# A graph layer in two stages: gathers run 12 chunks ahead of the scatters, and the dense stage deals its work out anew between GpSimd and VectorE

## The chip, the cores and the metric

The kernel runs on one core of a Trainium2 chip. The metric is the time of one execution on the device in microseconds (us), lower is better. The core has five engines that each work through their own list of instructions in order: TensorE (PE, matrix products into PSUM), VectorE (DVE), ScalarE (ACT), GpSimd (POOL) and SyncE (SP, which here only issues DMA transfers). Engines wait for each other through semaphores. A wait blocks everything behind it on its engine.

## The reference, cut to what matters

```python
# 100000 nodes with 48 features, 25000 edges (src, dst), sorted by dst
gate  = silu(edge_attr @ W1.T + b1) @ W2.T + b2
gate += sum(emb[z[src]] * (emb[z[dst]] @ adaptW.T), -1, keepdims=True)
cw    = where(dist < 6, 0.5 * (cos(pi * dist / 6) + 1), 0)
mj    = node_mult[dst]
msg   = gate * x[dst] * (cw * mj)[:, None]
agg   = segment_sum(msg, src) / clip(segment_sum(mj, src), 1e-8)[:, None]
y     = layernorm(x + agg) * gamma + beta
out   = layernorm(x + y)
```

## The kernel before

The **edge stage** takes the edges in 49 chunks of 512, each as 4 groups of 128. For each group GpSimd issues one gather of table rows (line 404: 48 features, the multiplier and the type of the destination node) and one scatter with addition (line 418) of 128 rows of 49 numbers into `sums`, a table in HBM with one row for each node. Rows of a scatter that name one node twice are first added up within the chunk: VectorE's `compare` (line 701) builds masks of equal sources, TensorE's `group` (lines 902 to 904) multiplies the masks with the messages, ScalarE's `evacuate` (line 535) copies the result to `agg`, and the rows that were added into another get a row outside the table as their index (`idx`, line 745). Before the change this is done in pairs of groups, so two scatters may go out together, and the next two wait until they have landed (`s_sc`). GpSimd's turn on chunk c is two gathers, two scatters of chunk c-4, two gathers, two scatters; the gathers fill a ring of 4 chunks, and a buffer is free when its chunk's message is done (`s_msg`). The last 4 chunks have scatters only.

The rest of a chunk's work stands between: VectorE's `partner` (677), TensorE's `spread` (847), ScalarE's `one_hot` (506, 510), the products `layer1`, `pairs`, `layer2` and `lookup` (857, 866, 876, 889), VectorE's `select` (684), ScalarE's `gates` (526), VectorE's message. SyncE loads `src_row` and the edge attributes of chunks to come, and one piece of x in each turn, so that x lies in SBUF (`xc`, its mean taken off) when the edge stage ends.

Ahead of the first chunk, 28 transfers of 686 KB clear `sums`. ScalarE issues them (line 467), between its other loads, and after them it computes the cosine (line 487) on which VectorE's set-up waits. The first scatter waits for all of them (`s_zero`).

The **dense stage** takes the nodes in 46 pieces of 17 rows on each of 128 partitions (816 numbers). All engines run `turns`: in turn n each engine does its step of another piece, so six turns lie between a piece's first step and its last. Before the change, in turn n: VectorE's maximum `rm` and reciprocal `rt` of piece n's totals (801, 811); GpSimd's agg/tot of piece n (454); VectorE's addition of `xc` for piece n-1 (820), ScalarE's square (599); VectorE's sum of squares (783), ScalarE's root (574), VectorE's reciprocal (795) and GpSimd's product (446, and 2 rows of 17 on VectorE, 805) for piece n-2; GpSimd's product with gamma for piece n-3 (442); VectorE's sum `vsum` (777), TensorE's sum of beta, x, y and minus the mean in PSUM (937 to 947), ScalarE's square (590) for piece n-4; VectorE's sum (789), root (583), reciprocal (816) and its share of the last product (824, rows 14 to 16) for piece n-5; ScalarE's share of that product (562, rows 0 to 13) for piece n-6, after which `s_o` counts up.

SyncE brings the sums of a piece in two transfers (`fetch`, 327) and stores the result (`store`, 332) from one list in program order. It is not touched by the change:

```python
first = TRAIL + 2              # TRAIL = 7
for k in range(first):
    fetch(k, k)
    if k >= TRAIL:
        store(k - TRAIL, k - TRAIL)
...
        fetch(i * TRING + (first + k), first + k)
        store(i * TRING + (first + k - TRAIL), first + k - TRAIL)
```

`store(k)` waits for `s_o` and `s_op` of piece k, `fetch(k)` for the buffer of piece k-4 (`s_t`).

Of the kernel before, what the change touches and what calls it, by code (L numbers as in the profile page):

```python
# [32 lines left out]
assert (NCH - PEEL) % RING == 0  # L33
# [4 lines left out]
LOADS = 11  # L38
# [31 lines left out]
OA, OB, OC = 7, 11, 14  # L70
UA = 15
# [4 lines left out]
def gnn_resnorm(nc, x, table, src_row, cols, src_col, weight, attr, z_rows, z_before, w1, b1, w2, emb_t, adapt_t,  # L76
# [3 lines left out]
    with ctx:  # L80
# [10 lines left out]
        xc = sb("xc", [P, XJ, H], F32)  # L91

# [11 lines left out]
        def carve3(j, k, dt=F32, parts=P):  # L104
# [5 lines left out]
        clear = carve(CLEAR_J * S)  # L110
        over = at[0]
        mask = [carve(2 * 3 * P) for _ in range(2)]
# [16 lines left out]
        col = [carve(C, I32) for _ in range(RING)]  # L129
        tg = [carve3(C, W) for _ in range(RING)]  # L130
# [4 lines left out]
        agg = [carve3(C, S) for _ in range(2)]  # L135
        wj_a, wb_a = carve(C), carve(C)
        cnt, moved, adapt, z2 = carve(C), carve(C), carve(C), carve(C)
        picked = carve3(C, NZ, BF16)
        found = carve3(C, ZW, BF16)
        msum = carve3(C, 1)  # L140
        xsum = carve3(2 * CJ, 1)
        srci = carve(NT, I32)
        srcf, trash, cw, zcol = carve(NT), carve(NT), carve(NT), carve(NT)
        zdiff = carve3(ZK, ZW, BF16)
        tri = carve(2 * P)
# [9 lines left out]
        embs, vts = carve(NZ, parts=G), carve(NZ, parts=G)  # L155
        adps = carve(G, parts=G)
        pair = [carve(NZ, BF16, parts=NZ) for _ in range(3)]
        prest = carve(NZ, parts=NZ)
# [3 lines left out]
        agg_t = [carve3(CJ, S) for _ in range(TRING)]  # L162
        y_t = [carve3(CJ, H) for _ in range(TRING)]
        z_t = [carve3(CJ, H) for _ in range(TRING)]
        sq1 = carve3(CJ, H)
        sq2 = carve3(CJ, H)
# [4 lines left out]
        eps = sb("eps", [P, 1], F32)  # L171
        identf = sb("identf", [P, P], F32)
# [3 lines left out]
        rm = sb("rm", [P, CJ, 1], F32)  # L176
        rt = [sb(f"rt{n}", [P, CJ, 1], F32) for n in range(2)]
        ss = [sb(f"ss{n}", [P, CJ, 1], F32) for n in range(2)]
        sd = [sb(f"sd{n}", [P, CJ, 1], F32) for n in range(2)]
        rs1 = [sb(f"rs1_{n}", [P, CJ, 1], F32) for n in range(2)]  # L180
        rs2 = [sb(f"rs2_{n}", [P, CJ, 1], F32) for n in range(TRING)]
# [9 lines left out]
        p_z = ps  # L191

# [6 lines left out]
        s_col = [sem(f"s_col{r}") for r in range(RING)]  # L199
        s_row = [sem(f"s_row{r}") for r in range(RING)]  # L200
        s_tg = [sem(f"s_tg{r}") for r in range(RING)]
# [39 lines left out]
        s_rm, s_rt, s_t, s_y, s_q1, s_s1, s_d1, s_r1, s_u, s_v, s_vs, s_pv, s_z, s_q2, s_s2, s_d2, s_r2, s_o, s_op, s_ud = (  # L241
            sem(n) for n in ("s_rm", "s_rt", "s_t", "s_y", "s_q1", "s_s1", "s_d1", "s_r1", "s_u", "s_v", "s_vs",
                             "s_pv", "s_z", "s_q2", "s_s2", "s_d2", "s_r2", "s_o", "s_op", "s_ud"))

        block = ctx.enter_context(nc.Block())

        def chunks(eng, body, start=PEEL, end=NCH):

            for c in range(start):
                body(c, c)  # L250
            assert start >= PEEL - 1 and (end - start) % RING == 0
            with eng.Fori(0, (end - start) // RING) as i:
                for k in range(RING):
                    body(i * RING + (start + k), start + k)

# [13 lines left out]
        def turns(eng, body):  # L269

            for n in range(TPEEL):
                body(n, n, lambda lag, n=n: n >= lag)
            with eng.Fori(0, (NST - TPEEL) // TRING) as i:
                for k in range(TRING):
                    body(i * TRING + (TPEEL + k), TPEEL + k, lambda lag: True)
            for n in range(NST, NST + LAST):
                body(n, n, lambda lag, n=n: n - lag < NST)
# [3 lines left out]
        def _(sp):  # L283
# [4 lines left out]
            def load(m, f, ahead=True):  # L288

                if ahead:  # L290
# [170 lines left out]
        def _(act):  # L461
# [11 lines left out]
            for n in range(2):  # L473
                zero(n)
# [535 lines left out]
```

## Time and profile before

| | |
|---|---|
| time, median of 3 runs | 1006.74 us (1006.56 to 1006.96) |
| profiled execution, first to last instruction | 1006.5 us |
| GpSimd busy | 776.6 us (77%) |
| TensorE busy | 635.6 us (63%) |
| VectorE busy | 629.5 us (63%) |
| ScalarE busy | 497.8 us (49%) |
| bytes moved by DMA | 105.91 MB, mean 105 GB/s |

Busy shares are averages over the set-up, the edge stage (up to about 727 us) and the dense stage; each has its own limit and has to be read by itself. The span is the time between the first and the last instruction; the profiled execution was as long as the timed runs.

### The profile page before, as it was taken

The numbers are of one execution on the slowest core, as the hardware profiler recorded it, in microseconds if no ns is written. First come the engines' busy times: TensorE is split into PE (matmuls) and PEld (weight loads), VectorE is DVE, ScalarE is ACT, GpSimd is POOL, SyncE is SP. The second block draws the span as 40 slices with busy tenths as digits, with TensorE's granted clock in tenths as the row PEclk, the third lists the DMA queues.
The fourth block names the chain that finished last, engine by engine and source line by source line (L and its number), as shares of the span: only waits on it lengthen the run. The fifth ranks groups of instructions, "written<-read, shape, count | busy, mean of one in ns | idle before, by whom it ended". The sixth has DMA issues, their size and how long they took to land.

```text
span 1006.5 us, 14862 instructions
## 1 busy us (share of the span) xinstructions
PE 635.6 (63%) x3098; PEld 482.2 (48%) x3098; DVE 629.5 (63%) x2213; ACT 497.8 (49%) x1466; POOL 776.6 (77%) x551
## 2 busy tenths in 40 slices
PE   0057665666567766666666666654048888888885
PEld 0046665555556656555555666553024444444442
DVE  1155555555555555555555555544089999999995
ACT  0046444434344444433434444431038888888888
POOL 7006777777777777777777787775499999999993
PEclk9997556665666556655666565666579999999998
DMA  9954333444444444444344443321234444444432
GB/s 319 414 199 106 65 65 68 76 76 76 76 77 76 76 65 66 69 74 76 76 76 76 76 76 71 66 14 8 31 113 133 136 165 137 161 142 163 139 133 99
DMA packets 84977, 105.91 MB, mean 105 GB/s; under 512 B 44242, under 2 KB 63074, under 8 KB 84962
## 3 DMA queue, kind: packets, MB, share of 16 engines
q1 hardware_dynamic: 45168, 74.98, 24.7%
q0 software_dynamic: 34496, 9.96, 13.6%
q10 hardware_dynamic: 5298, 20.81, 5.2%
q8 instruction: 4, 0.07, 0.0%
q14 instruction: 11, 0.09, 0.0%
HBM read 61.92 MB, written 43.79 MB: 105 GB/s over the span
## 4 chain that ended last, share of the span: by engine, by line
issue 36%; POOL 27%; DMA 15%; DVE 12%; ACT 3%; PE 2%; POOLq 1%; DVEq 0%; SPq 0%; ACTq 0%
POOL sums L418 16%; DMA sums<-arena 15%; POOL arena L404 11%; DVE vsum L777 3%; DVE ss L789 2%; DVE arena L820 1%; DVE arena L824 1%; DVE rs L795 1%; ACT arena L562 1%; DVE rt L811 1%; DVE rs L816 1%; PE ps L947 0%; DVE rm L801 0%; PE ps L889 0%; DMA arena<-sums 0%
## 5 line engine op out<-in xcount | busy, mean ns | idle before, releaser
L418 POOL DMA_INDIRECT sums<-arena x196 | 318.2, 1624 | 99.3 <-issue 60.8
L404 POOL DMA_INDIRECT arena<-in_table,arena x196 | 195.6, 998 | 105.5 <-issue 97.6
L506 ACT ACTIVATE arena<-ps,arena 128x512 bf16<-128x512 f32 x49 | 33.6, 687 | 315.8 <-PE ps L847 313.5
L677 DVE CAST arena<-arena 128x4 bf16<-128x4 int32 x49 | 10.8, 220 | 247.9 <-DMA arena<-in_table,arena 247.0
L847 PE MATMUL ps<-arena 128*128 128x128 bf16 x196 | 29.5, 305 | 209.3 <-DVE arena L677 209.3
L562 ACT ACTIVATE arena<-ps,rs 128x48 f32<-128x48 f32 x644 | 141.1, 340 | 0.0
L499 ACT ACTIVATE arena<-arena 128x512 bf16<-128x512 int32 x196 | 130.6, 727 | 11.3 <-issue 11.3
L889 PE MATMUL ps<-arena 128*128 128x196 bf16 x784 | 127.2, 350 | 0.2
L847 PEld LDWEIGHTS ps<-arena 128*128 128x128 bf16 x196 | 17.2, 131 | 223.4 <-DVE arena L677 165.9
L889 PEld LDWEIGHTS ps<-arena 128*128 128x128 bf16 x784 | 110.3, 143 | 8.2 <-issue 0.5
L454 POOL TENSOR_TENSOR arena<-arena,rt 128x816 f32<-128x816 f32 x46 | 105.6, 2295 | 5.7 <-DVE rt L811 5.7
L942 PE MATMUL ps<-arena,identf 128*128 128x480 f32 (+1 forms) x184 | 72.0, 514 | 44.8 <-POOL arena L442 44.8
L947 PE MATMUL ps<-vsum,mean_w 128*128 128x480 f32 (+1 forms) x184 | 73.9, 524 | 38.9 <-DVE vsum L777 38.9
L442 POOL TENSOR_TENSOR arena<-arena,gam 128x816 f32<-128x816 f32 x46 | 88.3, 1920 | 0.2
L820 DVE TENSOR_TENSOR arena<-arena,xc 128x816 f32<-128x816 f32 x46 | 86.0, 1870 | 0.0
L684 DVE SCALAR_TENSOR_TENSOR arena<-arena,ps 128x196 bf16<-128x196 f32 x196 | 74.0, 414 | 12.1 <-PE ps L889 9.5
L526 ACT ACTIVATE arena<-ps,arena 128x48 f32<-128x48 f32 x196 | 60.6, 389 | 37.1 <-issue 31.6
L938 PE MATMUL ps<-xc,identf 128*128 (+2 forms) x184 | 78.7, 513 | 0.0
L599 ACT ACTIVATE arena<-arena 128x816 f32<-128x816 f32 x46 | 40.6, 884 | 73.4 <-DVE arena L820 73.4
L701 DVE SCALAR_TENSOR_TENSOR arena<-arena 128x128 f32<-128x128 int32 x196 | 74.0, 414 | 0.2 <-issue 0.2
L942 PEld LDWEIGHTS ps<-arena,identf 128*128 128x128 f32 x184 | 35.2, 192 | 74.3 <-issue 65.9
L446 POOL TENSOR_TENSOR arena<-arena,rs 128x720 f32<-128x720 f32 x46 | 68.4, 1487 | 2.9 <-DVE rs L795 2.9
(111 smaller groups left out, 1415.7 us busy)
## 6 DMA issues: line engine op xcount, KB each, us to landing
sums<-arena ACTq DMA_DIRECT2D x28, 686.0 KB, 13.0
out<-arena SPq DMA_DIRECT2D x45, 408.0 KB, 2.6
xc<-in_x SPq DMA_DIRECT2D x44, 408.0 KB, 4.4
arena<-in_src_row SPq DMA_DIRECT2D x49, 256.0 KB, 3.4
arena<-sums SPq DMA_DIRECT2D x45, 220.5 KB, 2.8
arena<-sums SPq DMA_DIRECT2D x45, 196.0 KB, 2.8
arena<-in_attr SPq DMA_DIRECT2D x49, 80.0 KB, 4.0
arena<-in_table,arena POOLq DMA_INDIRECT x196, 2.5
```

Source lines behind the costliest of these rows:

```text
L404: pool.indirect_dma_start(tg[r][:, t, :], None, table, bass.IndirectOffsetOnAxis(ap=col[r][:, t:t + 1], axis=0)).then_inc(s_tg[r], 16)
L418: pool.indirect_dma_start(sums, bass.IndirectOffsetOnAxis(ap=idx[r][:, t:t + 1], axis=0), agg[q][:, t, :], None, compute_op=ALU.add).then_ ...
L442: nc.gpsimd.tensor_tensor(y_t[q], y_t[q], gam[:, :, :].broadcast_to([P, CJ, H]), ALU.mult).then_inc(s_v, 1)
L454: nc.gpsimd.tensor_tensor(y_t[q], agg_t[q][:, :, 0:H], rt[f % 2][:, :, :].broadcast_to([P, CJ, H]), ALU.mult).then_inc(s_t, 1)
L499: last = nc.scalar.activation(above[f % 2][:, k, :], row[f % RING], ACT.Sign, bias=edge[:, k:k + 1])
L562: last = nc.scalar.activation(z_t[q][:, j, :], row_z(q, j, j + 1)[:, 0, :], ACT.Copy, scale=rs2[q][:, j, :])
L684: last = V.scalar_tensor_tensor(found[:, t, :], nodes[:, :], zcol[:, bass.ds(c * C + t, 1)], p_look[g][:, b * ZW:(b + 1) * ZW], ALU.is_equ ...
L701: last = V.scalar_tensor_tensor(mask[q][:, g * 3 * P + b * P:g * 3 * P + b * P + (b + 1) * P], row[r][:, 2 * g * P:(2 * g + b + 1) * P], s ...
L820: V.tensor_tensor(y_t[q], y_t[q], xc[:, bass.ds(k * CJ, CJ), :], ALU.add).then_inc(s_y, 1)
L889: last = mm(p_look[g][:, b * ZW:(b + 1) * ZW], above[f % 2][:, k, t * P:(t + 1) * P], zdiff[:, k, :], start=(k == 0), stop=(k == ZK - 1))
L938: mm(row_z(q, a, b), identf[:, :], xc[:, bass.ds(k * CJ + a, b - a), :], start=False, stop=False)
L942: last = mm(row_z(q, a, b), identf[:, :], y_t[q][:, a:b, :], start=False, stop=False)
```

## The change

- **Scatters by chunks.** Masks and group sums now run over all 4 groups of a chunk (10 blocks of 128 x 128 for 6), so the 4 scatters of a chunk go out together, and one wait stands ahead of them. `agg` has 3 buffers.
- **Gathers ahead.** All indices are loaded once (`cols`), the gathers fill a ring of 12 chunks (48 gathers) ahead of the first scatter, and the other 148 are dealt out behind the scatters of the first 45 chunks.
- **Clears on SyncE.** 14 transfers of twice the size, behind all set-up loads; ScalarE issues none, so its cosine follows its loads. The zeros and some set-up arrays lie in a part of `xc` that x fills last.
- **No loops in the edge stage**; in the dense stage a loop body of 12 turns for 4.
- **Dense stage.** GpSimd: the addition of `xc` (piece n-1), gamma for rows 0 to 11 (n-3), the whole product with 1/sd (n-2). VectorE: agg/tot with 1/tot read from PSUM (`p_rt`), gamma for rows 12 to 16 from PSUM (`p_gam`), rows 12 to 16 of the last product. The maximum and reciprocal of the totals are taken for two pieces at once in even turns, at the head of VectorE's turn. The two sums of squares, the two roots and the two reciprocals of a turn become one each, twice as wide. ScalarE keeps rows 0 to 11 of the last product, and its root's table is loaded ahead of the stage. The sums in PSUM have a ring of 3 for 4.

The core of the diff:

```diff
+TG = 12
+AHEAD = 12
+TAIL = 4
+ARING = 3
...
+            sp.wait_ge(s_clear, 2)
+            sp.wait_ge(s_w, 16 * LOADS)
+            sp.wait_ge(s_src, 16)
+            for n in range(2):
+                sp.dma_start(sums_p[:, n * CLEAR_J * S:(n + 1) * CLEAR_J * S], clear).then_inc(s_zero, 16)
+            for c in range(2, RING):
+                load(c)
+            for n in range(2, CLEARS):
+                sp.dma_start(sums_p[:, n * CLEAR_J * S:(n + 1) * CLEAR_J * S], clear).then_inc(s_zero, 16)
...
+            def scatter(c):
+
+                r, q = c % RING, c % ARING
+                pool.wait_ge(s_ev, c + 1)
+                pool.wait_ge(s_idx, c + 1)
+                if c == 0:
+                    pool.wait_ge(s_zero, 16 * CLEARS)
+                else:
+                    pool.wait_ge(s_sc, c * 16 * C)
                 pool.sem_inc(s_pool, 1)
...
+                for t in range(C):
                     pool.indirect_dma_start(sums, bass.IndirectOffsetOnAxis(ap=idx[r][:, t:t + 1], axis=0),
                                             agg[q][:, t, :], None, compute_op=ALU.add).then_inc(s_sc, 16)
...
+            first = AHEAD * C
+            for g in range(first):
+                gather(g)
+            spread = NCH - TAIL
+            for c in range(NCH):
+                scatter(c)
+                if c < spread:
+                    for g in range(first + (NT - first) * c // spread, first + (NT - first) * (c + 1) // spread):
+                        gather(g)
```

GpSimd's turn of the dense stage:

```diff
             def turn_t(n, f, on):
+                if on(1):
...
+                    nc.gpsimd.tensor_tensor(y_t[q], y_t[q], xc[:, bass.ds(k * CJ, CJ), :], ALU.add).then_inc(s_y, 1)
                 if on(3):
...
+                    nc.gpsimd.tensor_tensor(y_t[q][:, 0:GA, :], y_t[q][:, 0:GA, :], gam[:, :, :].broadcast_to([P, GA, H]),
+                                            ALU.mult).then_inc(s_v, 1)
                 if on(2):
...
+                    pool.wait_ge(s_rs, n - 1)
+                    nc.gpsimd.tensor_tensor(y_t[q], y_t[q], rs[f % 2][:, 0:CJ, :].broadcast_to([P, CJ, H]),
                                             ALU.mult).then_inc(s_u, 1)
```

ScalarE's turn of the dense stage:

```diff
             def turn_t(n, f, on):
                 if on(6):
+                    act.wait_ge(s_rs, n - 2)
+                    act.wait_ge(s_out[(f - 6) % TRING], nth(n - 6, f - 6, TRING, 16))
+                    act.wait_ge(s_op, n - 5)
+                    scaled(f - 6, (f - 1) % 2, 0, OA)
+                if on(2) or on(5):
+                    a, b = 0 if on(2) else CJ, 2 * CJ if on(5) else CJ
+                    act.wait_ge(s_ss, n - 1)
...
+                    nc.scalar.activation(sd[:, a:b, :], ss[:, a:b, :], ACT.Sqrt, scale=1.0 / H, bias=eps[:, :]).then_inc(s_sd, 1)
                 if on(6):
+                    scaled(f - 6, (f - 1) % 2, OA, OC).then_inc(s_o, 1)
```

VectorE's turn of the dense stage:

```diff
             def turn_t(n, f, on):
+                if on(0) and f % 2 == 0:
+                    r, h = f % TRING, f // 2 % 2
+                    for i in range(2):
+                        dve.wait_ge(s_agg[r + i], nth(n, f, TRING, 32))
...
+                    V.tensor_scalar(p_rm, agg_all[:, r * CJ:(r + 2) * CJ, H:S], TOT_MIN, None, ALU.max).then_inc(s_rm, 2)
+                    dve.wait_ge(s_rm, n + 2)
...
+                    V.reciprocal(p_rt[h], p_rm).then_inc(s_rt, 2)
                 if on(4):
...
                     V.reduce_sum(vsum[h][:, :, :], y_t[q], axis=AX_X).then_inc(s_vs, 1)
+                if on(2) or on(5):
...
+                    V.reduce_sum(ss[:, a:b, :], sq[:, a:b, :], axis=AX_X).then_inc(s_ss, 1)
                 if on(0):
+                    q, h, i = f % TRING, f // 2 % 2, f % 2
+                    dve.wait_ge(s_rt, n + 1)
...
+                    V.tensor_tensor(y_t[q], agg_t[q][:, :, 0:H],
+                                    p_rt[h][:, i * CJ:(i + 1) * CJ, :].broadcast_to([P, CJ, H]), ALU.mult).then_inc(s_t, 1)
+                if on(2) or on(5):
...
+                    V.reciprocal(rs[f % 2][:, a:b, :], sd[:, a:b, :]).then_inc(s_rs, 1)
+                if on(3):
...
+                    V.tensor_tensor(y_t[q][:, GA:CJ, :], y_t[q][:, GA:CJ, :], p_gam.broadcast_to([P, CJ - GA, H]),
+                                    ALU.mult).then_inc(s_vd, 1)
```

## Rows read from the trace of the kernel before

**Rows 1.** Windows: busy of PE, PEld, DVE, ACT, POOL; clock, DMA share, GB/s.

```profile
0.00:50.00 50.00, 0.60 (x2) 0.18 (x2) 6.46 (x23) 1.65 (x2) 20.91 (x37) 1.00 0.97 366
...
150.00:600.00 450.00, 291.32 (x1699) 262.89 (x1698) 251.11 (x1191) 189.37 (x408) 355.93 (x273) 0.60 0.43 73
...
800.00:950.00 150.00, 125.81 (x376) 62.83 (x376) 150.00 (x270) 128.23 (x513) 150.00 (x81) 1.00 0.46 152
```

**Rows 2.** Costliest groups of the page, GpSimd: busy, mean ns | idle before.

```profile
L418 POOL DMA_INDIRECT sums<-arena x196 | 318.2, 1624 | 99.3 <-issue 60.8
L404 POOL DMA_INDIRECT arena<-in_table,arena x196 | 195.6, 998 | 105.5 <-issue 97.6
```

**Rows 3.** Timeline of GpSimd: start, us, line; idle before, and its releaser.

```profile
6.33 1.15 POOL L404 DMA_INDIRECT arena<-in_table,arena  x1 [0.19 <-issue]
...
25.55 0.95 POOL L404 DMA_INDIRECT arena<-in_table,arena  x1 [0.30 <-issue]
...
79.65 1.62 POOL L418 DMA_INDIRECT sums<-arena  x1 [4.71 <-DVE arena L745]
...
679.07 1.54 POOL L418 DMA_INDIRECT sums<-arena  x1 [2.62 <-DMA sums<-arena]
...
723.36 1.54 POOL L418 DMA_INDIRECT sums<-arena  x1 [0.30 <-issue]
```

**Rows 4.** Timeline of VectorE in the set-up.

```profile
16.74 0.26 DVE L620 TENSOR_SCALAR arena<-arena 128x196 f32<-128x196 f32 x1 [15.32 <-DMA bet<-in_beta]
...
46.26 0.26 DVE L633 TENSOR_SCALAR arena<-arena 128x196 f32<-128x196 f32 x1 [26.56 <-ACT arena L487]
```

**Rows 5.** Timeline of TensorE over one turn of the edge stage.

```profile
395.87 0.50 PE L902 MATMUL ps<-arena 128*128 128x49 f32 x2
...
398.30 1.40 PE L866 MATMUL ps<-arena 119*128 119x119 bf16 x12
...
407.71 0.61 PE L847 MATMUL ps<-arena 128*128 128x128 bf16 x4 [4.39 <-DVE arena L677]
```

**Rows 6.** Groups of instructions by line, 700 to 960 us: busy, mean ns.

```profile
L442 POOL TENSOR_TENSOR arena<-arena,gam 128x816 f32<-128x816 f32 x40 | 76.2, 1906 | 0.0
...
L446 POOL TENSOR_TENSOR arena<-arena,rs 128x720 f32<-128x720 f32 x41 | 61.1, 1489 | 1.5 <-DVE rs L795 1.5
L783 DVE TENSOR_REDUCE ss<-arena 128x17 f32<-128x816 f32 x41 | 40.6, 990 | 2.0 <-ACT arena L599 1.9
...
L824 DVE TENSOR_TENSOR arena<-ps,rs 128x144 f32<-128x144 f32 x37 | 10.9, 294 | 0.0
```

**Rows 7.** Timeline at the head of the dense stage.

```profile
726.50 19.54 SPq L327 DMA_DIRECT2D arena<-sums  x16
...
731.63 0.18 DVE L801 TENSOR_SCALAR rm<-arena 128x17 f32<-128x17 f32 x1 [1.60 <-DMA arena<-sums]
...
740.73 0.80 DVE L801 TENSOR_SCALAR rm<-arena 128x17 f32<-128x17 f32 x1
```

**Rows 8.** Timeline of one turn of the dense stage.

```profile
850.33 0.99 DVE L777 TENSOR_REDUCE vsum<-arena 128x17 f32<-128x816 f32 x1
...
851.24 0.99 DVE L783 TENSOR_REDUCE ss<-arena 128x17 f32<-128x816 f32 x1
...
852.30 0.35 ACT L574 ACTIVATE sd<-ss,eps 128x17 f32<-128x17 f32 x1
...
852.50 0.91 ACT L562 ACTIVATE arena<-ps,rs 128x48 f32<-128x48 f32 x4
```

**Rows 9.** Timeline of SyncE: one store and the fetch behind it.

```profile
849.57 0.36 SPq L332 DMA_DIRECT2D out<-arena  x1
850.13 0.86 SPq L327 DMA_DIRECT2D arena<-sums  x2
```

**Rows 10.** Line 327 from 780 to 960 us: what its transfers took.

```profile
DMA to landing us min/median/max: 2.5/2.8/3.1
```

**Rows 11.** Timeline at the tail: VectorE's `vsum` of the first turn without a new piece.

```profile
984.64 0.99 DVE L777 TENSOR_REDUCE vsum<-arena 128x17 f32<-128x816 f32 x1
```

More of the change, by code:

```diff
@@ L62 @@
 XLOOP = (NCH - PEEL) * CJ
+CLEAR_ROW = 700
+SETUP_ROW = 680
+FREE_PIECE = SETUP_ROW // CJ
 SET_PHASE = 10
@@ L191, in gnn_resnorm @@
         p_z = ps
+        p_gam = ps[ZRING][:, 0, 64:64 + H].rearrange("p (j k) -> p j k", j=1)
+        p_rm = ps[ZRING][:, 0, 128:128 + 2 * CJ].rearrange("p (j k) -> p j k", k=1)
+        p_rt = [ps[ZRING][:, n, 0:2 * CJ].rearrange("p (j k) -> p j k", k=1) for n in range(2)]
         s_w = sem("s_w")
@@ L240, in gnn_resnorm @@
         s_out = [sem(f"s_out{q}") for q in range(TRING)]
-        s_rm, s_rt, s_t, s_y, s_q1, s_s1, s_d1, s_r1, s_u, s_v, s_vs, s_pv, s_z, s_q2, s_s2, s_d2, s_r2, s_o, s_op, s_ud = (
-            sem(n) for n in ("s_rm", "s_rt", "s_t", "s_y", "s_q1", "s_s1", "s_d1", "s_r1", "s_u", "s_v", "s_vs",
-                             "s_pv", "s_z", "s_q2", "s_s2", "s_d2", "s_r2", "s_o", "s_op", "s_ud"))
+        s_rm, s_rt, s_t, s_y, s_q1, s_q2, s_ss, s_sd, s_rs, s_u, s_v, s_vs, s_pv, s_z, s_o, s_op = (
+            sem(n) for n in ("s_rm", "s_rt", "s_t", "s_y", "s_q1", "s_q2", "s_ss", "s_sd", "s_rs", "s_u", "s_v", "s_vs",
+                             "s_pv", "s_z", "s_o", "s_op"))
+        s_gam, s_vd = sem("s_gam"), sem("s_vd")
         block = ctx.enter_context(nc.Block())
[L247 to L254, printed above, removed]
         def nth(c, first, ring, each):
@@ new lines, in _ @@
+            sums_p = sums.rearrange("(p j) c -> p (j c)", p=P)
+            sp.dma_start(cols[:, :], dst_col).then_inc(s_col, 16)
+            sp.dma_start(srci[:, :], src_col).then_inc(s_src, 16)
+            for c in range(2):
+                load(c)
[4 more added lines that the diff above has]
+                sp.dma_start(sums_p[:, n * CLEAR_J * S:(n + 1) * CLEAR_J * S], clear).then_inc(s_zero, 16)
@@ L759, in _ @@
             partner(0, 0)
-            chunks(dve, chunk, PEEL - 1, NCH - 1)
+            for c in range(NCH - 1):
+                chunk(c, c)
             chunk(NCH - 1, NCH - 1, more=False)
@@ L923, in _ @@
             lookup(0, 0)
-            chunks(pe, turn, PEEL - 1, NCH - 1)
+            for c in range(NCH - 1):
+                turn(c, c)
             turn(NCH - 1, NCH - 1, more=False)
```

377 lines of the change are left out of this document (154 added, 223 removed).

## The prediction

> **What bounds the kernel now.** I read the windows by stage first, since the page's shares mix stages with different limits. In the edge stage (150 to 600 us) [rows 1] no engine is full, and GpSimd is the busiest at 355.93 of 450 us. Its busy time leaves out what lies between its instructions, so the page's groups come next [rows 2]: a scatter takes 1.624 us, a gather 0.998, and the timeline shows 0.30 us ahead of each even when nothing is late [rows 3]. A chunk of four and four is therefore 4 x 1.924 + 4 x 1.298 = 12.89 us of GpSimd. TensorE's turn agrees from the other side: its idle time of 4.39 us goes back to VectorE's `partner` (line 677), which by the code waits for a chunk's gathers [rows 5]. So the edge stage is GpSimd's issue of indirect transfers. All of it is 196 x 1.924 + 196 x 1.298 = 631.5 us; it lasts from 6.33 to 723.36 + 1.54 = 724.9 us [rows 3]. The other 87 us are the reader's first find: after 16 gathers the ring is full at 26.5 us and GpSimd has next to nothing to issue until 79.65, because ScalarE issues the clears and VectorE's set-up waits 26.56 us for its cosine [rows 3, 4]; and at the end each pair waits for the pair before to land, 2.62 us where 0.30 would do [rows 3].
>
> In the dense stage (800 to 950 us) [rows 1] VectorE and GpSimd are both busy 150.00 of 150 us. A part of that is waiting: VectorE's maximum took 0.18 us at the head of the stage and 0.80 us while GpSimd was working [rows 7].
>
> **The edge stage, part by part.** *Gathers ahead.* 48 gathers run without a wait from 6.3 us, at (25.55 - 6.33)/15 = 1.28 us each [rows 3]: 61.5 us, to 67.8. The first scatter then needs the clears and chunk 0. Clears: 28 x 686 KB = 19.67 MB at the 366 GB/s of the first window [rows 1] are 54 us; they now start behind the set-up loads, no later than these landed before (16.74 us, with clears among them) and hardly before the first gather at 6.33, so they end between 60 and 71 [rows 3, 4]. Chunk 0: from VectorE's first step behind the cosine to the first scatter were 79.65 - 46.26 = 33.4 us [rows 3, 4]; that step can come 26.56 us earlier, at 20, so chunk 0 is ready near 53 us. I take 67.8 for the first scatter.
> *Steady state.* 196 scatters are 377.1 us and the 148 other gathers 192.1 us, 11.6 to 12.0 us a chunk. The wait of a chunk's scatters for those before is covered by 3 or 4 gathers, 3 x 1.298 + 0.3 = 4.2 us against 2.62 in the drain; before, two covered it.
> *Drain.* 4 waits at 2.62 - 0.30: 9.3 us. *Left over.* Before, 724.9 - 79.65 = 645.3 us held 377.1 + 178 x 1.298 = 608.1 of issue and 8 drain waits of 2.3; 18.6 us remain for late landings and loop ends. With more cover and no loops I take 6, bounds 0 and 18.6.
> Sum: 6.3 + 61.5 + 377.1 + 192.1 + 9.3 + 6 = 652.3 us for the end of the last scatter, 72.6 earlier. Fetching starts 726.50 - 724.9 = 1.6 us later: T0 = 653.9.
> *Costs hidden by this.* TensorE's group sum grows from 6 products to 10: the six took 398.30 - 395.87 = 2.43 us in a window with a mean granted clock of 0.60, between the levels of 1.2 and 2.4 GHz, so +1.6 us on the 291.32/450 of a turn of some 13 us, 8.4, for which it is busy now [rows 1, 5]. That is 10.0 of 12.0 us. VectorE's longer masks, 512 columns at about 1 ns each, are half a microsecond on an engine busy 251 of 450 [rows 1, 6]. If this cover failed, each 0.5 us beyond 12.0 would cost 24 us.
>
> **The dense stage, part by part.** VectorE's cost from two rows [rows 6]: (0.990 - 0.294)/(816 - 144) = 1.04 ns per number and 0.145 us fixed; operations overlap by 0.08 us (0.99 long, 0.91 apart) [rows 8]. So 816 numbers are 0.91, 1632 are 1.76 (1.84 to their end), 240 are 0.31, 34 are 0.10 to 0.18. Reads and writes in PSUM I price like line 824, which reads PSUM and shows no wait under a busy GpSimd. A VectorE turn: `vsum` 0.91, the wide sum 1.76, agg/tot 0.91, reciprocal 0.1, gamma 0.31, last product 0.31: 4.3 us; an even turn has maximum and reciprocal ahead, 0.5, so 4.8.
> GpSimd: the addition like line 442, also two full operands, 1.91; gamma 12/17 of 1.906, 1.35; the product 17/15 of 1.489, 1.69: 4.95 us, down from a full 5.6. ScalarE loses 2 of 14 small products and a root. By engines alone a turn would be 4.95 us.
>
> But one wait is late next, and I think it decides. The maximum now stands first in even turns n and waits for the sums of pieces n **and n+1**. SyncE's list is unchanged: `fetch(n+1)` stands behind `store(n-7)`, which waits for `s_o` of piece n-7. ScalarE counts that up in turn n-1, and now only behind that turn's one root, so behind VectorE's wide sum of the odd turn n-1. Before, piece n+1 was needed in turn n+1, by an operation late in the turn, so the fetch had over a turn to spare. From the odd turn's start to the maximum of the next even turn there are now: `vsum` 0.91, wide sum 1.84, to the root 0.07 (851.24 + 0.99 to 852.30), root and four small products 852.30 to 853.41 = 1.11, to SyncE 0.1 [rows 8], store to fetch 0.56, second half's issue 0.86 - 0.33 (half of it) = 0.5 [rows 9], landing 2.8 [rows 10], to VectorE 0.07: 8.0 us, where the odd turn has only 4.3 of work. Nothing covers the rest: VectorE works in order, and behind the waiting maximum stand `vsum`, the sums, agg/tot, and thus GpSimd's next addition, TensorE's mean and ScalarE's squares. Two turns: 4.8 + 8.0 = 12.8 us (bounds 12.3, shortest landing and fuller overlap, and 13.6, longest landing, no overlap), 6.4 a turn against 5.6 before.
> When it starts: the first 8 fetches stand ahead of any store, so turn 8 is the first to wait. Up to there GpSimd sets the pace. The second piece landed 5.1 us after T0 [rows 7]; maximum, reciprocal and product 1.4; two additions 3.8; about 1.2 (estimate) until the first reciprocal; product, addition, gamma 4.95: first `vsum` (turn 4) at T0 + 16.5. Three turns of 4.95 to the `vsum` of turn 7, 31.4, and 8.0 to turn 8: T0 + 39.4. Turns 8 to 43 are 18 pairs, 230.4 us; turns 44 and 45 9.1. The six turns without new pieces took 1006.5 - 984.64 = 21.9 us [rows 11]; with two small products less and the roots joined I take 21.
> Sum: 653.9 + 39.4 + 230.4 + 9.1 + 21 = **953.8 us** against the profiled span of 1006.5, which is the median of the runs to 0.3 us. So the dense stage loses 20 us of what the edge stage wins.
>
> *The maximum and the port.* The maximum was held back 0.80 - 0.18 = 0.62 us while GpSimd worked [rows 7]; at 19 even turns this would be 12 us, and the sum 966. I take nothing, because GpSimd has pauses in a turn of 6.4 us and the maximum now writes to PSUM as line 824 reads it; 0.62 stays in the range. The Trainium skill (Vector Engine (DVE) Microarchitecture Reference, 5.1 Performance modes) says that the mode with both read ports needs source and destination in SBUF, and (GPSIMD Engine Reference, Key points) that such modes or two SBUF inputs contend with GpSimd; by that rule the maximum into PSUM doesn't wait and the sum stays 954. The wait of the row agrees with the second half; the first half no run here shows yet.
>
> **Rivals.** *As planned:* the fetch is early enough after all, every turn 4.95 us. Then turn 46 starts at T0 + 31.4 + 39 x 4.95 = 224.5 and the end is 653.9 + 224.5 + 21 = 899 us. For it speaks that all engines fit; against it the order of SyncE's list. Chance 0.09.
> *The edge stage wins less,* since TensorE or late landings set a chunk to 12.5 to 13 us: 978 to 1004. For it: single late landings are among the 18.6 us left over; against it the cover of 4.2 us. Chance 0.09.
> *Slower than before,* by landings of four scatters: if those of a chunk were worked off one behind the other, so that the third and fourth each add 1.62 us to 2.62, the wait would be 5.9 us, 1.7 more than the cover, on 45 chunks 76 us: 1030. It decides from 1.2 us a chunk. Against it: in the old turn pairs left every 6.4 us with no pile-up. Chance 0.04.
> *Edges win, the dense stage loses 20 us,* as summed: 0.76, in 930 to 978 (T0 645 to 665, pairs 12.3 to 13.6). The other 0.02 lie within 0.2%, about what a measurement of this kernel can tell from no change.
>
> The predicted time is 954 us, the range 930 to 978. It leaves out the planned case, the poorer edge stage and the slower case. Faster 0.94, same 0.02, slower 0.04.
>
> **What the profile would show.** Right: GpSimd without a pause from 6 us on, the first scatter near 68 us, chunks 12 us apart, dense stage from about 654 us; in it VectorE idle some 3.5 us ahead of line `p_rm` in every even turn from turn 8, released by the transfer of the sums, and GpSimd and TensorE well below full. Wrong: dense turns of 5 us with GpSimd full (the wait is not there), a first scatter at 80 us or later (clears), TensorE full in the edge stage, or scatters idle on `s_sc`.

## The result, and the profile after

The changed kernel takes 984.4 us (982.45 to 985.88, 4 runs) against 1006.85 us (1006.56 to 1007.25, 4 runs) of the kernel before beside it: a ratio of 0.9772, 95% interval 0.9754 to 0.979. It is faster, as forecast, but by 22 us and not by 53, and it lies above the range of 930 to 978. The profiled execution spans 983.7 us. It shows the predicted stall in its place, and most terms of the sum longer than predicted. In what follows "for [rows 1]" means the counterpart of those rows in the changed kernel.

The windows of the changed kernel, for [rows 1] (stretch, us; busy us of each engine; granted clock, DMA share, GB/s):

```profile
0.00:50.00 50.00, 20.22 (x120) 17.34 (x121) 26.20 (x115) 18.34 (x34) 38.93 (x55) 0.89 0.90 339
150.00:600.00 450.00, 289.89 (x1993) 267.67 (x1994) 269.97 (x1201) 193.00 (x413) 358.88 (x266) 0.68 0.43 76
800.00:950.00 150.00, 120.66 (x311) 57.95 (x312) 106.59 (x155) 92.82 (x352) 105.37 (x66) 0.87 0.37 124
```

In the last row GpSimd is busy for 105 of 150 us and VectorE for 107, where both had 150 before: the dense stage now waits. The timeline of GpSimd in the edge stage, for [rows 3]:

```profile
68.97 1.62 POOL L440 DMA_INDIRECT sums<-arena  x1 [0.95 <-DMA sums<-xc]
...
633.45 1.55 POOL L440 DMA_INDIRECT sums<-arena  x1 [2.43 <-DMA sums<-arena]
...
659.40 1.55 POOL L440 DMA_INDIRECT sums<-arena  x1 [0.30 <-issue]
```

The groups of the page, for [rows 2], show the same operations as before at nearly the same price (mean ns 1635 and 1004, before 1624 and 998); the set-up of VectorE, for [rows 4], waits 0.24 us for its cosine instead of 26.56:

```profile
L440 POOL DMA_INDIRECT sums<-arena x196 | 320.4, 1635 | 77.8 <-issue 56.3
L426 POOL DMA_INDIRECT arena<-in_table,arena x196 | 196.8, 1004 | 59.6 <-issue 52.6
```

```profile
14.62 0.26 DVE L626 TENSOR_SCALAR arena<-arena 128x196 f32<-128x196 f32 x1 [0.24 <-ACT arena L486]
```

In GpSimd's timeline the first scatter comes at 69.0 us (before, 79.65), held for the last 0.95 us by the clears; the last one ends at 660.95 instead of 724.9. One set in the middle shows what is late there (timeline of all engines, some rows left out):

```profile
419.88 0.33 SPq L305 DMA_DIRECT2D arena<-in_src_row  x1
419.93 1.54 POOL L440 DMA_INDIRECT sums<-arena  x1 [0.30 <-issue]
...
420.73 0.43 SPq L330 DMA_DIRECT2D xc<-in_x  x1
...
427.28 0.16 DVE L737 TENSOR_TENSOR arena<-arena 128x4 int32<-128x4 f32 x1 [6.88 <-DMA sums<-arena]
...
427.69 1.00 DVE L745 SCALAR_TENSOR_TENSOR xc<-arena,xc 128x816 f32<-128x816 f32 x1
428.11 2.06 POOL L440 DMA_INDIRECT sums<-arena  x1 [2.77 <-ACT arena L534]
```

The fourth scatter of this set was issued at 419.93 and landed only 7.3 us later (3.2 is the median), while a row transfer and a piece of x were on their way. VectorE (`idx`) and ScalarE (`evacuate`) waited for the landing, and GpSimd then waited for ScalarE. The scatter that followed took 2.06 us instead of some 1.56; it started 0.42 us behind VectorE's update of x (line 745), and the run on late landings comes back to that. TensorE's group sum, now 10 products, takes 2.33 us in one turn, at a granted clock of 1.00, and 4.34 in the next, at 0.50 (its levels are 1.2 and 2.4 GHz), for [rows 5]; its waits, here 3.71 us for ScalarE, leave room for that:

```profile
404.79 2.33 PE L901 MATMUL ps<-arena 128*128 128x49 f32 x20
...
412.48 2.79 PE L888 MATMUL ps<-arena 128*128 128x196 bf16 x16 [3.71 <-ACT arena L498]
...
416.40 4.34 PE L901 MATMUL ps<-arena 128*128 128x49 f32 x20
```

The dense stage: groups of instructions from 708 to 960 us, for [rows 6], GpSimd first and then VectorE (busy us, mean ns of one, idle time before them and what ended it).

```profile
L458 POOL TENSOR_TENSOR arena<-arena,xc 128x816 f32<-128x816 f32 x38 | 72.7, 1914 | 0.0
L467 POOL TENSOR_TENSOR arena<-arena,rs 128x816 f32<-128x816 f32 x38 | 59.2, 1558 | 75.4 <-DVE rs L811 75.2
L462 POOL TENSOR_TENSOR arena<-arena,gam 128x576 f32<-128x576 f32 x38 | 53.3, 1403 | 0.0
```

```profile
L801 DVE TENSOR_TENSOR arena<-arena,ps 128x816 f32<-128x816 f32 x37 | 37.0, 999 | 13.2 <-PE ps L942 12.6
...
L774 DVE TENSOR_SCALAR ps<-arena 128x34 f32<-128x34 f32 x18 | 4.0, 221 | 54.1 <-DMA arena<-sums 54.1
```

The very last row is the predicted wait: 18 maxima, one in each second turn, with 54.1 us of waiting ahead of them, released by the transfer of the sums. GpSimd's 75 us ahead of its product are the same wait handed on. One pair of turns (timeline of all engines, the rows on the path), for [rows 8, 9]:

```profile
811.88 0.22 DVE L774 TENSOR_SCALAR ps<-arena 128x34 f32<-128x34 f32 x1 [3.36 <-DMA arena<-sums]
...
816.85 0.99 DVE L785 TENSOR_REDUCE vsum<-arena 128x17 f32<-128x816 f32 x1
816.95 0.92 ACT L589 ACTIVATE arena<-ps 128x480 f32<-128x480 f32 x2
...
817.96 1.85 DVE L794 TENSOR_REDUCE ss<-arena 128x34 f32<-128x1632 f32 x1
...
819.85 0.32 ACT L578 ACTIVATE sd<-ss,eps 128x34 f32<-128x34 f32 x1 [0.44 <-DVE ss L794]
...
820.08 0.86 ACT L563 ACTIVATE arena<-ps,rs 128x48 f32<-128x48 f32 x4
...
821.11 0.35 SPq L354 DMA_DIRECT2D out<-arena  x1
...
821.74 0.86 SPq L349 DMA_DIRECT2D arena<-sums  x2
...
825.20 0.22 DVE L774 TENSOR_SCALAR ps<-arena 128x34 f32<-128x34 f32 x1 [3.10 <-DMA arena<-sums]
```

The chain is read downwards: the odd turn's wide sum at 817.96, its root, four small products, the store at 821.11 that waits for them, the fetch behind it, its landing, and only then the next maximum, 13.3 us after the one before. The transfers themselves are as quick as in [rows 10] (line 349, 780 to 960 us):

```profile
DMA to landing us min/median/max: 2.5/2.8/3.4
```

The 12.6 us that VectorE's product (801) waits for TensorE lie in the odd turns, beside the store and the fetch, and lengthen nothing: after it VectorE is done by 822.1 and waits until 825.20, and in every other pair from turn 8 on, too, it still waited more than 1 us for the landing.

### The profile page after: what moved, and what is told of

It is laid out like the page before. It is cut to its first block, busy times and chain, and to the rows that moved or that the text cites. A ratio compares the mean times of both kernels' runs of the same rounds, so it can differ in the third digit from the quotient of the medians.

```text
span 983.7 us, 13460 instructions
## 1 busy us (share of the span) xinstructions
PE 663.8 (67%) x3490; PEld 504.8 (51%) x3490; DVE 616.3 (63%) x2083; ACT 474.4 (48%) x1332; POOL 743.0 (76%) x551
## 4 chain that ended last, share of the span: by engine, by line
POOL 43%; DMA 23%; issue 21%; PE 4%; DVE 4%; ACT 3%; ACTq 1%; SPq 0%; POOLq 0%; DVEq 0%
POOL sums L440 26%; DMA sums<-arena 18%; POOL arena L458 7%; POOL arena L426 6%; POOL arena L462 5%; DMA arena<-in_attr 3%; DVE ss L794 1%; DMA arena<-sums 1%; PE ps L942 1%; PE ps L947 1%; ACT arena L563 1%; PE ps L937 1%; ACT arena L534 1%; POOL arena L467 1%; DMA bet<-in_beta 1%
## 5 line engine op out<-in xcount | busy, mean ns | idle before, releaser
L440 POOL DMA_INDIRECT sums<-arena x196 | 320.4, 1635 | 77.8 <-issue 56.3
L426 POOL DMA_INDIRECT arena<-in_table,arena x196 | 196.8, 1004 | 59.6 <-issue 52.6
L888 PEld LDWEIGHTS ps<-arena 128*128 128x128 bf16 x784 | 107.7, 142 | 141.9 <-ACT arena L498 134.3
L901 PEld LDWEIGHTS ps<-arena 128*128 128x128 f32 x980 | 166.4, 258 | 11.4 <-DVE arena L748 2.7
L901 PE MATMUL ps<-arena 128*128 128x49 f32 x980 | 159.7, 334 | 2.5 <-DVE arena L748 2.5
L467 POOL TENSOR_TENSOR arena<-arena,rs 128x816 f32<-128x816 f32 x46 | 71.7, 1558 | 78.1 <-DVE rs L811 77.9
L563 ACT ACTIVATE arena<-ps,rs 128x48 f32<-128x48 f32 x552 | 116.5, 338 | 0.1
L694 DVE SCALAR_TENSOR_TENSOR arena<-arena 128x128 f32<-128x128 int32 x196 | 99.9, 547 | 0.0
L677 DVE SCALAR_TENSOR_TENSOR ps<-arena,ps 128x196 f32<-128x196 f32 x196 | 74.8, 423 | 33.9 <-PE ps L888 33.9
L458 POOL TENSOR_TENSOR arena<-arena,xc 128x816 f32<-128x816 f32 x46 | 88.0, 1913 | 8.8 <-DVE arena L801 8.8
L794 DVE TENSOR_REDUCE ss<-arena 128x34 f32<-128x1632 f32 (+1 forms) x49 | 85.4, 1742 | 7.5 <-ACT arena L589 3.8
L947 PEld LDWEIGHTS ps<-vsum,mean_w 128*128 128x128 f32 x184 | 38.2, 217 | 81.9 <-issue 77.0
```

Of the source, the lines that this page charges most:

```text
L426: pool.indirect_dma_start(tg[r][:, t, :], None, table, bass.IndirectOffsetOnAxis(ap=cols[:, g:g + 1], axis=0)).then_inc(s_tg[r], 16)
L440: pool.indirect_dma_start(sums, bass.IndirectOffsetOnAxis(ap=idx[r][:, t:t + 1], axis=0), agg[q][:, t, :], None, compute_op=ALU.add).then_ ...
L458: nc.gpsimd.tensor_tensor(y_t[q], y_t[q], xc[:, bass.ds(k * CJ, CJ), :], ALU.add).then_inc(s_y, 1)
L563: last = nc.scalar.activation(z_t[q][:, j, :], row_z(f % ZRING, j, j + 1)[:, 0, :], ACT.Copy, scale=rs[h][:, CJ + j, :])
L694: last = V.scalar_tensor_tensor(mask[q][:, o:o + (t + 1) * P], row[r][:, 0:(t + 1) * P], srcf[:, bass.ds(c * C + t, 1)], tri[:, (C - 1 - t ...
L794: V.reduce_sum(ss[:, a:b, :], sq[:, a:b, :], axis=AX_X).then_inc(s_ss, 1)
```

## The experiments

**Does the order of SyncE's list make the stall?** The first run fetches each piece two turns earlier, and so takes the fetch from behind the store of the turn just ending:

```diff
-TRAIL = 7
+TRAIL = 9
...
-            first = TRAIL + 2
+            first = TRAIL + 4
```

> SyncE's list lags the stores by 9 pieces for 7, so fetch(n+1) stands behind store(n-9) and no longer behind store(n-7); nothing else differs from the changed kernel. Theory F (the maximum of an even turn waits for a fetch that stands behind a store of the turn before): the wait ahead of the maximum goes, turns 8 to 45 take 4.9 us (GpSimd full) for 6.7, and 984 us become 913 (905 to 925). Rival R1 (the transfer itself is late, by landing or by bandwidth, wherever it stands in the list): 984 within 3 us. Rival R2 (behind the wait the engines hold each other up, as VectorE's product now waits for TensorE at times): turns of 5.5 us, 936.

Measured: 917.6 us (914.7 to 921.5), a ratio of 0.911 [0.906, 0.916] to the kernel before. A pair of turns from 783.71 to 793.46 took 9.75 us, 4.88 a turn, and from 750 to 850 us the windows show engines that are nearly full:

```profile
750.00:850.00 100.00, 94.14 (x285) 47.41 (x284) 96.29 (x141) 84.73 (x328) 96.89 (x61) 1.00 0.52 172
```

From the first fetch to the end were 918.3 - 667.7 = 250.6 us, against 983.7 - 662.6 = 321.1 in the changed kernel. Two constants give 70 us of the stage back (67 of the whole time, since the first fetch came 5 us later here), so the stall was the place of the fetch.

**Or the maximum that takes two pieces at once?** Here SyncE's list stays as it is, and the maximum and 1/tot are made for one piece in each turn, so that piece n+1 is needed a turn later:

```diff
-                if on(0) and f % 2 == 0:
-                    r, h = f % TRING, f // 2 % 2
-                    for i in range(2):
-                        dve.wait_ge(s_agg[r + i], nth(n, f, TRING, 32))
+                if on(0):
+                    r, h, i = f % TRING, f // 2 % 2, f % 2
+                    dve.wait_ge(s_agg[r], nth(n, f, TRING, 32))
...
```

> SyncE's list as in the changed kernel, but the maximum and the reciprocal of 1/tot are taken for one piece in every turn, still first in the turn, so turn n needs piece n alone. Theory F: fetch(n) was let go one turn earlier than fetch(n+1), so the wait goes as in the run with the early fetch; VectorE has two more small operations in two turns, turns of 5.0 to 5.1 us, 920 us (912 to 932). R1: 984 within 3.

Measured: 910.6 us (909.5 to 911.8, 2 runs), ratio 0.904 [0.900, 0.909]. A turn took 4.77 us (784.59 to 789.36), GpSimd was busy for 98.9 of 100 us, and from the first fetch to the end were 907.7 - 662.3 = 245.4 us. The stall needs both, the maximum of two pieces and the fetch behind the store; either alone is harmless. The second maximum and reciprocal, 0.18 + 0.28 us, cost nothing that the time shows.

**The edge stage alone,** with the dense stage of the kernel before:

```diff
-TPEEL = 10
...
+TPEEL = 6
...
-OA, OC = 8, 12
-GA = 12
+OA, OB, OC = 7, 11, 14
+UA = 15
...
```

> The changed edge stage and set-up with the dense stage of before, one part of the change alone. Theory F with stages that don't touch each other: the last scatter as in the changed kernel at 661 us and 280 us behind it as before: 943 us (939 to 948). Rival R3 (the dense stage is slow because of what the new edge stage leaves to it: late x, a colder TensorE, busy queues): 960 or more.

Measured: 946.0 us (942.2 to 948.3), ratio 0.940 [0.936, 0.944]. The first fetch came at 660.5 us, and 279.9 us were left to the end, as before (1006.5 - 726.5 = 280.0). So the stages add up: the edge stage wins some 64 us (726.5 - 662.6), and the new dense stage loses 41 in the changed kernel (321.1 - 280.0), where it wins 35 without its stall (280.0 - 245.4 in the run before this one).

**Which part of the odd turn holds the store?** All 12 small products ahead of the root, instead of 8 ahead and 4 behind:

```diff
-                    scaled(f - 6, (f - 1) % 2, 0, OA)
+                    scaled(f - 6, (f - 1) % 2, 0, OC).then_inc(s_o, 1)
...
-                if on(6):
-                    scaled(f - 6, (f - 1) % 2, OA, OC).then_inc(s_o, 1)
```

> In the changed kernel ScalarE makes all 12 small products ahead of the root of the turn, so s_o no longer stands behind VectorE's wide sum. Theory F: s_o of the odd turn comes 0.8 us earlier (small products start when the square before them ends, 12 x 0.2 us, where now root and four of them end 1.1 us behind the wide sum), so a pair of turns loses 0.8 us, 18 pairs 14 us: 970 (965 to 975). R1: 984 within 3.

Measured: 960.1 us (958.8 to 960.9), ratio 0.953 [0.949, 0.957]: 24 us less than the changed kernel, where 14 were expected. Its timelines of ScalarE and SyncE show why:

```profile
792.85 2.41 ACT L563 ACTIVATE arena<-ps,rs 128x48 f32<-128x48 f32 x12
795.49 0.32 ACT L578 ACTIVATE sd<-ss,eps 128x34 f32<-128x34 f32 x1 [0.23 <-DVE ss L792]
```

```profile
795.43 0.36 SPq L354 DMA_DIRECT2D out<-arena  x1
```

The store now waits neither for the four products nor for VectorE's wide sum and the root. It stands 795.43 - 787.57 = 7.9 us behind the maximum of its pair, against 821.11 - 811.88 = 9.2; 18 pairs by 1.37 us are 24.7. The stall is shorter but still there, 12.25 us in this pair, because the fetch still follows the store.

**Late landings in the edge stage.** Piece k of x waits until the scatters of chunk k-2 have landed, so that piece and row transfer no longer start beside the fourth scatter of a set:

```diff
+                if k >= 2:
+                    sp.wait_ge(s_sc, (k - 1) * 16 * C)
                 lo = k * CJ
                 sp.dma_start(xc[:, lo:lo + CJ, :], x_v[:, lo:lo + CJ, :]).then_inc(s_xp[k % RING], 16)
```

> The changed kernel with one wait more on SyncE: from chunk 2 on, the x piece of chunk k is issued only once the scatters of chunk k-2 have landed. In the changed kernel some sets of four scatters landed up to 5.8 us after their last issue where 2.4 us is usual, with an x piece of 408 KB issued shortly before. Theory L (the x and row transfers, when they happen to run beside the fourth scatter, delay its landing): the piece then starts just after a landing, some 8 us ahead of the next, and the late landings go; the first fetch of the dense stage comes at 653 to 657 us instead of 662.6, and the time is 974 to 979 us. Rival M (the late landings have another cause, or SyncE's row transfers are now the late ones, since they stand behind the waiting piece): first fetch at 662 to 665 us, 983 to 987 us.

Measured: 972.4 us (970.4 to 974.3), ratio 0.967 [0.964, 0.969], and the first fetch at 645.8 us, 16.7 us earlier; 5 to 10 were expected. That is clear of the spread: in the seven executions that have the edge stage of the changed kernel the first fetch came between 660.5 and 667.7. The scatters from 100 to 500 us, changed kernel first, then this one:

```profile
L440 POOL DMA_INDIRECT sums<-arena x128: 1543/1563/2256, 104.5 to 494.6; - x128
...
DMA to landing us min/median/max: 3.1/3.2/7.3
```

```profile
L442 POOL DMA_INDIRECT sums<-arena x135: 1542/1571/1897, 103.1 to 499.6; - x135
...
DMA to landing us min/median/max: 3.0/3.2/4.7
```

127 steps in 390.1 us are 3.07 us a scatter, 134 in 396.5 are 2.96. Taken one by one, 23 of the 128 landed 4.1 us or more after their issue in the changed kernel, 20 of them with a piece of x issued between 0.2 us ahead of the scatter and 3.4 us behind it; here 5 of 135 did. But the late landings are only half of the gain, as the groups of this run's page show beside the 320.4 and 77.8 us of the changed kernel:

```profile
L442 POOL DMA_INDIRECT sums<-arena x196 | 311.8, 1591 | 69.5 <-issue 58.8
```

GpSimd sat idle ahead of its scatters for 8.3 us less, and the scatters themselves took 8.6 us less. What lengthens them can be read from the traces, though no run tries it by itself. VectorE's update of x (line 745, both inputs in SBUF) stands in its list behind the wait for the same landing, and a gather or scatter that GpSimd starts within 0.7 us behind it nearly always takes longer: 18 started so in the changed kernel, in sum 9.2 us longer than the usual 0.98 and 1.56 us; in this run 7 did, with 2.7 us.

Some 3 us of what the edge stage gained were lost again behind the first fetch (970.2 - 645.8 = 324.4 us against 321.1); the cause stays open.

**The piece of x, or the rows?** On top of the last run, the row transfers wait for VectorE's mask, which puts them beside the fourth scatter again, while the pieces stay behind the landing:

```diff
+                if 3 <= k < NCH - RING:
+                    sp.wait_ge(s_mask, k + RING - 1)
                 if k + RING < NCH:
                     load(k + RING)
```

> The kernel with x pieces issued behind a landing (972.4 us) and one wait more: the two row transfers of a chunk (256 KB and a small one) wait for VectorE's mask of the chunk before, which comes about 0.1 us after the fourth scatter of a set is issued, as they did in the changed kernel; the x pieces stay behind the landing. Theory X (the 408 KB piece is what delays a scatter's landing): landings stay at 3 to 4 us and the time at 968 to 977 us. Rival R (256 KB of rows beside the fourth scatter delay it as well): landings of 5 us and more come back in about half of the sets, first fetch at 655 to 663 us, 980 to 990 us. If the rows themselves now come too late for ScalarE's comparison, which needs them about 4 us after their issue, that shows as ScalarE waiting for the row transfer and not for the scatters.

Measured: 979.2 us (978.9 to 981.4), ratio 0.973 [0.970, 0.976], first fetch at 656.4 us: between the two. The scatters of this run from 100 to 500 us, and what ScalarE waited for from 100 to 660:

```profile
DMA to landing us min/median/max: 3.0/3.2/5.2
```

```profile
ACT arena L502 <- DMA arena<-in_attr: 39.1, 14, 4.5
```

22 of 131 scatters landed 4.1 us or more after their issue, 20 of them with rows issued between 0.5 us ahead and 1.6 us behind. So rows without x (256 KB, and 80 KB of edge attributes) go with landings 1 to 2 us later, and rows with 408 KB of x with up to 2.7, once 4.1. But neither the late landings nor ScalarE's waits for the row transfers made GpSimd wait longer, though the run is 7 us slower than the one before. Its groups show what grew:

```profile
L444 POOL DMA_INDIRECT sums<-arena x196 | 316.9, 1617 | 67.7 <-issue 58.3
L430 POOL DMA_INDIRECT arena<-in_table,arena x196 | 204.3, 1042 | 59.6 <-issue 51.1
```

Ahead of its scatters GpSimd sat idle for 67.7 us against 69.5 in the run before; the scatters took 5.1 us longer and the gathers 7.4 (196.9 us there). Again these are instructions that start just behind VectorE's update of x, now 23 with 12.6 us in sum:

```profile
211.96 1.00 DVE L749 SCALAR_TENSOR_TENSOR xc<-arena,xc 128x816 f32<-128x816 f32 x1
212.09 1.69 POOL L430 DMA_INDIRECT arena<-in_table,arena  x1 [0.30 <-ACT arena L538]
```

All 16 that started up to 0.35 us behind an update took at least 0.5 us more than usual. That the update holds them is read from this coincidence; a run without it is missing.

**Does the place of the small operands matter?** Both runs stand on the one with early fetches (917.6 us), where GpSimd and VectorE are nearly full. In the first, 1/tot lies in SBUF:

```diff
-        p_rt = [ps[ZRING][:, n, 0:2 * CJ].rearrange("p (j k) -> p j k", k=1) for n in range(2)]
+        p_rt = [sb(f"rt{n}", [P, 2 * CJ, 1], F32) for n in range(2)]
```

> The changed kernel with pieces fetched two turns earlier (917.6 us), and 1/tot in SBUF instead of PSUM, so that VectorE's product of 816 has both inputs in SBUF again. In the kernel before, an addition with two SBUF inputs took 1.87 us beside a working GpSimd; with 1/tot in PSUM the product takes 1.00 us. Theory P (two SBUF inputs of one VectorE instruction shut GpSimd out or are held by it): the product takes 1.7 to 2.0 us, VectorE, already busy for 96 of 100 us, becomes the bound at 5.4 to 5.8 us a turn, and the time is 940 to 965 us. Rival N (the place of 1/tot changes nothing): 914 to 922 us, product 0.9 to 1.1 us.

Measured: 942.2 us (941.9 to 942.6), ratio 0.937 [0.935, 0.938], 25 us more. The timelines of VectorE and GpSimd:

```profile
784.59 1.00 DVE L801 TENSOR_TENSOR arena<-arena,rt 128x816 f32<-128x816 f32 x1
...
789.57 1.54 DVE L801 TENSOR_TENSOR arena<-arena,rt 128x816 f32<-128x816 f32 x1
```

```profile
784.64 2.22 POOL L462 TENSOR_TENSOR arena<-arena,gam 128x576 f32<-128x576 f32 x1
```

GpSimd's gamma product starts 0.05 us behind VectorE's product and takes 2.22 us instead of 1.40: it is held for most of that product. In the next turn, as in most, VectorE started second, and its product took 1.54 instead of 1.00. The time is as expected, but not the engine: GpSimd becomes the bound, busy for 100.00 of 100 us, and not VectorE (94.08), whose product was expected at 1.7 to 2.0 us. In the second run the maximum goes to SBUF:

```diff
-        p_rm = ps[ZRING][:, 0, 128:128 + 2 * CJ].rearrange("p (j k) -> p j k", k=1)
+        p_rm = sb("rm", [P, 2 * CJ, 1], F32)[:, :, :]
```

> The changed kernel with pieces fetched two turns earlier (917.6 us), and the maximum of tot written to SBUF instead of PSUM, so that this one small instruction of every second turn has its source and its destination in SBUF. In the kernel before such a maximum started 0.80 us late at a busy GpSimd, against 0.18 us. Theory P: it is held for up to one GpSimd instruction (0.6 us by the row before, at most 1.9 us), which VectorE pays once in two turns: 0.6 by 24 pairs is 14 us at most, less what VectorE has spare (some 4 us of 100): 920 to 933 us. Rival N: nothing, 914 to 921 us.

Measured: 934.6 us (933.1 to 936.0), ratio 0.929 [0.927, 0.931], 17 us more, just above what was expected. VectorE, and GpSimd beside it:

```profile
788.15 1.19 DVE L774 TENSOR_SCALAR rm<-arena 128x34 f32<-128x34 f32 x1
```

```profile
787.75 1.56 POOL L467 TENSOR_TENSOR arena<-arena,rs 128x816 f32<-128x816 f32 x1
```

A maximum of 34 numbers takes 1.19 us because it ends only with GpSimd's product (787.75 + 1.56 = 789.31); into PSUM it takes 0.21. So the place of a few numbers, SBUF for PSUM, costs 25 us in one line and 17 us in the other where the stage is full.

**Both mends together:** one piece at a time, and x pieces behind a landing.

> The changed kernel with the maximum and 1/tot of one piece in each turn (910.6 us) and, on top of it, x pieces issued only once the scatters of two chunks before have landed. If theory L holds, the gains add, since the dense stage starts from a common wait: 900 to 905 us. If the late landings have another cause: 909 to 913 us.

Measured: 893.5 us (893.0 to 894.5), ratio 0.888 [0.887, 0.890]: the fastest of all, 91 us below the changed kernel and somewhat below what was expected. First fetch at 646.9 us, 245.0 to the end. Its windows row has both engines of the dense stage full:

```profile
750.00:850.00 100.00, 96.96 (x292) 48.76 (x290) 99.03 (x165) 86.49 (x335) 99.13 (x63) 1.00 0.53 177
```

## Why the prediction was wrong in size and right in kind

*The mechanism was right, and is shown.* The maximum of pieces n and n+1 waits in every even turn from turn 8 for a fetch that stands behind the store of the turn before. Two runs that each mend one side of it take the stall away, and the rival in which the fetch is early enough did not come about in the changed kernel. The price of that rival, 224.5 + 21 = 245.5 us from the first fetch, was met by the run with one piece at a time (245.4), but that is luck: from turn 7 to turn 46 a turn took 4.81 us there and not 4.95, which saves 5.4 us, and the last six turns took 26.8 us and not 21. The prices of GpSimd nearly agree (1.91, 1.40 and 1.56 us against 1.91, 1.35 and 1.69). Of VectorE's the reciprocal was too low: in a turn it takes 0.28 us up to the next start (821.16 to 821.44), not 0.1.

*The sum was 30 us short, and of its terms that missed all but the drain erred the same way.* In the profiled execution against the sum's steps:

- First scatter 69.0 instead of 67.8 us (+1.2): the clears, which the prediction let end between 60 and 71 us, held it for 0.95 us.
- "Left over", late landings and the like: from 68.97 to 660.95 us, less the predicted issue of 377.1 + 192.1 us and less the drain's three waits of 7.3 - 0.9 = 6.4 us, 16.4 us remain, not 6 (+10.4). The drain came 2.9 us shorter, for the most part because it has three waits and I counted four. I took 6 because the cover of a set's landing rose from two gathers to three or four. That covers a landing that is late by under 2 us; but 23 of 128 landed 4.1 us or more after their issue, with x and rows started beside the fourth scatter. Some 12 us of the 16.4 are waits ahead of scatters, and the rest are instructions that took longer. The run with x behind a landing takes 16.7 us off by moving x, and the rows behind it, alone. The bound of 18.6 held. Together the first fetch came 8.7 us late. (A chunk of "11.6 to 12.0 us" is 11.6 with three gathers, 12.9 with four and 12.0 on average; the sum used the average.)
- Turn 8 began 40.7 us behind the first fetch (703.22) instead of 39.4 (+1.3).
- 18 pairs took 947.24 - 703.22 = 244.0 us, 13.56 each, instead of 230.4 (+13.6). This is the largest miss. On average the even turn took 5.01 us, not 4.8, and the odd one 8.55, not 8.0. By the pair shown, one of the shorter ones: the even turn took 816.85 - 811.88 = 4.97 us; in the odd turn the wide sum began 1.11 behind `vsum` and not 0.91, since it needs the square (line 589), which ended at 817.87; the store stood 0.17 and not 0.1 behind the products, and the fetch 0.63 behind the store (0.92 in every second pair, at the end of SyncE's loop) and not 0.56. So 8.35 us stood where 8.0 were summed. My upper bound of 13.6, "longest landing, no overlap", came out as the average, but not for its reason: the median landing was 2.8 us, as predicted.
- Turns 44 and 45 took 9.8 us instead of 9.1 (+0.7).
- The last six turns took 26.7 us (957.01 to 983.7) instead of 21 (+5.7). Here I misread [rows 11] by one turn. In the kernel before, the last maximum, piece 45's, starts at 976.40, and the first turn without a new piece thus at 979.11:

```profile
976.40 0.28 DVE L801 TENSOR_SCALAR rm<-arena 128x17 f32<-128x17 f32 x1
...
979.11 0.99 DVE L777 TENSOR_REDUCE vsum<-arena 128x17 f32<-128x816 f32 x1
```

The row at 984.64 is the turn after it. The six turns took 1006.5 - 979.1 = 27.4 us before and not 21.9. Less the 0.9 us that I allowed for the joint root and two small products that is 26.5, and the changed kernel's row agrees:

```profile
957.01 0.99 DVE L785 TENSOR_REDUCE vsum<-arena 128x17 f32<-128x816 f32 x1
```

*The step that failed* is first of all the price of the stalled chain, 12.8 us for a pair of turns that took 13.56. It was summed from the durations of the links, and left out the wide sum's wait for the square, the end of SyncE's loop and the true price of a reciprocal. The two other terms that were too small are what is left over in the edge stage (6 for 16.4) and the tail (21 for 26.7), a row read one turn off. The range failed with them. It was put together from bounds for T0 (645 to 665) and for a pair (12.3 to 13.6); both held, but both values lay near their upper ends, and the tail and turn 8 had no bounds. The upper ends with the predicted rest, 665 + 39.4 + 18 x 13.6 + 9.1 + 21, make 979 us, already above the 978 that I gave; with the tail read rightly they make 985, above the 983.7 of the profiled execution.

*The port* was rightly priced at nothing: the maximum into PSUM took 0.22 us beside a busy GpSimd. The 0.80 us of [rows 7] were also not the usual price before: in the full stage that maximum took 0.28 us (976.40), since it started shortly before the end of a GpSimd product (974.74 + 1.91 = 976.65). The half of the rule that no run had shown, from the Trainium skill (Vector Engine (DVE) Microarchitecture Reference, 5.1 Performance modes), agrees with the run that moved the maximum's destination to SBUF: 1.19 us instead of 0.21. For the product with two SBUF inputs the Trainium skill (SBUF — State Buffer, Who interferes with whom) says that it contends with a GpSimd instruction that reads SBUF, because its second input comes through the shared read interface, and that the shared ports are an exclusive lock; the gamma product of 2.22 us and the VectorE product of 1.54 us show it from both sides.

*The other rivals.* An edge stage held by TensorE was not seen: it was busy for 290 of 450 us, 7.8 us of a chunk where 10.0 were predicted. Landings worked off one behind the other, the price of the slower rival, are refuted: the third scatter of a set landed after a median of 3.2 us, the first after 3.3, and the fourth's 4.0 fell to 3.2 in the run with x behind a landing.

## What to carry to other kernels

When an operation is moved to the head of a turn, or made to serve two pieces at once, look at what its input's transfer stands behind in the queue: the same list of fetches and stores that was early enough before cost 70 us here. The plain sum of a chain's links came out too low here: look for the inputs of each link that come from elsewhere, put the forecast near the upper bound, and give every term of a sum a bound of its own, the tail included. Count the turns before taking a row for a certain turn. Bulk transfers that nobody waits for can still set the pace, by delaying small ones that somebody waits for; time their start, not only their size. And when a stage speeds up or slows down, look at the durations of its instructions as well as at their waits.

## What the runs showed of the hardware that I had not expected

- A scatter of 128 short rows lands 3.2 us after its issue, but up to 5.9 us, once 7.3, when a row transfer (256 KB) and a piece of x (408 KB) were issued beside it by another engine. The Trainium skill (DMA: Bandwidth & Descriptors, Issuing engines are not separate DMA queues) says that transfers of all issuing engines run interleaved on the same 16 DMA engines; the run that spaced them out agrees, 4.7 us at most from 100 to 500 us. The mean load was only 76 GB/s, with the DMA engines 43% busy.
- In the hold between VectorE and GpSimd a small instruction can wait for a whole large one: 34 numbers waited for the end of a 1.56 us product, and a 1.00 us product held a 1.40 us one for 0.8. GpSimd's issue of indirect transfers seems to be held in the same way: a gather took 1.69 us instead of 0.98 when it started 0.13 us behind a VectorE product with two SBUF inputs.
- With the stall, the mean granted clock of the dense stage was 0.86 (750 to 850 us), with TensorE busy for 80 of 100 us, so it spent part of the time at the lower of its levels, 1.2 and 2.4 GHz; in the six runs without the stall it was 1.00 in the same stretch, with TensorE busy for 84 to 97 us.
